# Two half-height matmuls side by side for each roll of a CIN kernel

### What does this kernel compute?

```python
# x: (256, 32, 64) float32 as batch b, field m, embedding d; W1 (64, 32, 32), W2 and W3 (64, 64, 32)
def layer(W, b, xk, x0):
    return einsum('ohm,bhd,bmd->bod', W, xk, x0) + b[None, :, None]
h1 = layer(W1, b1, x, x)
h2 = layer(W2, b2, h1, x)
h3 = layer(W3, b3, h2, x)
y = concatenate([h1, h2, h3], axis=1).sum(axis=2) @ W_out + b_out
```

### What was edited?

The matrix `rolls` had zero rows for the two kinds of squares, so half of the 128 rows of a roll added nothing. Now its lower 64 rows repeat the upper ones. The upper 64 rows serve the first 512 columns, from `stack`; the lower 64 rows serve the other 512, from a new tile `beside` whose partitions 64 to 127 hold x high and x low of these columns. Two transfers of 32x512 per chunk fill it. To make room, eight small setup tiles move into the second slot of `z`, and `x_all` keeps seven granules, the last of which is loaded over the first. In step with that the load of x two granules ahead comes after the copies to `x_rep` for two chunks.

```diff
-    rolls = np.concatenate([is_x & sums(col, row, t) for t in (CC, DD)], 1)
+    rolls = np.concatenate([sums(col, row, t) for t in (CC, DD)], 1)
...
-        x_all = sb("x_all", [P, GRANULES * COLS])
+        x_all = sb("x_all", [P, (GRANULES - 1) * COLS])
...
+        beside = sb("beside", [P, QUADS, BANK], F32R)
...
+        for_ac, for_ad = z[:, 1, 0, :], z[:, 1, 1, :]
...
-        setup = x_all[:, 3 * COLS:]
+        setup = x_all[:, 2 * COLS:]
...
+        def x_at(G):
+            return 0 if isinstance(G, int) and G == GRANULES - 1 else G * COLS
...
                     sp.dma_start(stack[FIELDS * k:FIELDS * (k + 1), g, :].bitcast(F32),
                                  parts[FIELDS * g:FIELDS * (g + 1), slot, k, :]).then_inc(stack_in[g], 16)
+                    if k < 2:
+                        sp.dma_start(beside[FIELDS * (k + 2):FIELDS * (k + 3), g, :].bitcast(F32),
+                                     parts[FIELDS * g:FIELDS * (g + 1), slot, k, BANK:]).then_inc(stack_in[g], 16)
...
-                if ahead:
-                    load_x(G + 2)
                 next_rep(0)
                 next_rep(1)
+                if ahead:
+
+                    load_x(G + 2)
...
-                pe.wait_ge(stack_in[g], 16 * KINDS * (G + 1))
+                pe.wait_ge(stack_in[g], 16 * STACKED * (G + 1))
                 if not first:
 
                     pe.wait_ge(LO[t], n)
-                for h in range(HALVES):
-                    mm = nc.tensor.matmul(sums[:, t, h, :], rolls[:, t, :],
-                                          stack[:, g, h * BANK:(h + 1) * BANK], start=True, stop=True)
+
+                up, down = slice(0, 2 * FIELDS), slice(2 * FIELDS, P)
+                nc.tensor.matmul(sums[:, t, 0, :], rolls[up, t, :], stack[up, g, 0:BANK], start=True, stop=True)
+                mm = nc.tensor.matmul(sums[:, t, 1, :], rolls[down, t, :], beside[down, g, :], start=True, stop=True)
```

More of the change, by code:

```diff
@@ L26 @@
 KINDS = 4
+STACKED = KINDS + 2
 MIX, MIX_HALF, EXCESS_C, EXCESS_D = range(4)
@@ L39, in constants @@
     row, col = np.arange(P)[:, None], np.arange(P)[None, :]
-    is_x, is_square = row < 2 * FIELDS, col >= 2 * FIELDS
+    is_square = col >= 2 * FIELDS
     def sums(index, fields, t):
@@ L88, in build @@
         x_sum = sb("x_sum", [P, GRANULES * BJ])
-        turns = sb("turns", [P, 4, P])
-        rolls_f = sb("rolls_f", [P, 2 * P])
+        for_ac, for_ad = z[:, 1, 0, :], z[:, 1, 1, :]
+        sym = for_ac[:, 0:4 * P].rearrange("p (s i) -> p s i", i=FIELDS)
+        rolls_f = for_ac[:, 4 * P:6 * P]
+        eight = for_ac[:, 6 * P:6 * P + FIELDS]
+        turns = for_ad[:, 0:4 * P].rearrange("p (t c) -> p t c", c=P)
+        w_sq = for_ad[:, 4 * P:6 * P].rearrange("p (t c) -> p t c", c=P)
+        low = for_ad[:, 6 * P:7 * P].rearrange("p (k m) -> p k m", m=FIELDS)
         rolls = sb("rolls", [P, 2, P], F32R)
@@ L98, in build @@
         v_rep = sb("v_rep", [UNITS, QUADS, FIELDS])
[L99 to L102, removed]
         w_hi = sb("w_hi", [P, TILES, P], F32R)
@@ L168, in build @@
         g_psum = acc[UNITS:P, :, 0:G_FIELDS * (FIELDS + 1)].rearrange("p a (b c) -> p a b c", c=FIELDS + 1)
+        def x_at(G):
+            return 0 if isinstance(G, int) and G == GRANULES - 1 else G * COLS
         def x_cols(G):
-            return x_all[:, bass.ds(G * COLS, COLS)]
+            return x_all[:, bass.ds(x_at(G), COLS)]
         def flat(t):
@@ L188, in rep @@
                     sp.dma_start(x_rep[FIELDS * k:FIELDS * (k + 1), g, :],
-                                 x_all[FIELDS * g:FIELDS * (g + 1), bass.ds(G * COLS, COLS)]).then_inc(rep_in[g], 16)
+                                 x_all[FIELDS * g:FIELDS * (g + 1), bass.ds(x_at(G), COLS)]).then_inc(rep_in[g], 16)
             def stack_kinds(G, g, slot):
@@ L197, in stack_kinds @@
                                  parts[FIELDS * g:FIELDS * (g + 1), slot, k, :]).then_inc(stack_in[g], 16)
+                    if k < 2:
+                        sp.dma_start(beside[FIELDS * (k + 2):FIELDS * (k + 3), g, :].bitcast(F32),
+                                     parts[FIELDS * g:FIELDS * (g + 1), slot, k, BANK:]).then_inc(stack_in[g], 16)
             sp.dma_start(w3_sb, W3.rearrange("o h m -> o (h m)")).then_inc(w3_in, 16)
             load_x(0)
-            sp.dma_start(rolls_f[:], rolls_in).then_inc(rolls_in_sb, 16)
+            sp.dma_start(rolls_f, rolls_in).then_inc(rolls_in_sb, 16)
             sp.wait_ge(x_in, 16)
@@ L229, in granule @@
                 sp.nop(nofuse=True)
+                next_rep(0)
+                next_rep(1)
                 if ahead:
                     load_x(G + 2)
-                next_rep(0)
-                next_rep(1)
                 next_stack(0)
@@ L385, in granule @@
                         for quad in range(QUADS):
-                            act.wait_ge(stack_in[quad], 16 * KINDS * (G + 1))
+                            act.wait_ge(stack_in[quad], 16 * STACKED * (G + 1))
                         x_high(G + 2, slot)
@@ L426, in _ @@
             dve.wait_ge(rolls_in_sb, 16)
-            nc.vector.tensor_copy(rolls[:].rearrange("p t c -> p (t c)"), rolls_f[:]).then_inc(rolls_ready, 1)
+            nc.vector.tensor_copy(rolls[:].rearrange("p t c -> p (t c)"), rolls_f).then_inc(rolls_ready, 1)
             dve.wait_ge(v_done, 1)
@@ L474, in _ @@
             dve.wait_ge(sym_done, 3)
-            nc.vector.tensor_reduce(eight[:], sym[:, 8:16, :].rearrange("p s i -> p i s"), AX_X, ALU.add).then_inc(sym_done, 1)
+            nc.vector.tensor_reduce(eight, sym[:, 8:16, :].rearrange("p s i -> p i s"), AX_X, ALU.add).then_inc(sym_done, 1)
             dve.wait_ge(sym_done, 4)
```

### What did one profiled run look like?

The page is one execution under the profiler, slowest core; times in us unless marked ns, Lnnn a source line. Parts: engine busy times, 40 slices in busy tenths (PEclk is TensorE's granted clock), DMA queues, the critical chain, the costliest instruction groups (busy, mean ns, idle before and its releaser), DMA issues.

```text
span 275.5 us, 3785 instructions
## 1 busy us (share of the span) xinstructions
PE 262.6 (95%) x1182; PEld 214.8 (78%) x1182; DVE 205.6 (75%) x197; ACT 212.9 (77%) x224; POOL 225.2 (82%) x122
## 2 busy tenths in 40 slices
PE   0999999889999999999999999999999999999996
PEld 0997787678888878887888788887888788888885
DVE  0067588758887788878886988878877888788782
ACT  0422679986779978898889888998889788878761
POOL 5020679999977999899989999899989998778880
PEclk9999999979999999999999999999999999999999
DMA  7979988098978827885688638882885378800000
GB/s 127 214 177 206 204 181 190 12 208 186 240 167 196 196 49 165 201 190 123 151 201 179 154 86 200 181 198 50 184 200 124 76 171 183 182 0 0 2 0 0
DMA packets 31854, 39.66 MB, mean 144 GB/s; under 512 B 23248, under 2 KB 23392, under 8 KB 31712
## 3 DMA queue, kind: packets, MB, share of 16 engines
q1 hardware_dynamic: 29168, 38.42, 62.7%
q10 hardware_dynamic: 2448, 1.05, 2.0%
q0 software_dynamic: 224, 0.01, 0.1%
HBM read 5.91 MB, written 0.00 MB: 21 GB/s over the span
## 4 chain that ended last, share of the span: by engine, by line
PE 85%; POOL 5%; DMA 3%; DVE 3%; ACT 2%; issue 1%; SPq 0%; ACTq 0%
PE acc L612 20%; PE acc L613 20%; PE acc L616 20%; PE sums L540 10%; PE acc L607 5%; PE acc L606 5%; POOL z_lo L274 3%; PE acc L558 3%; PE acc L549 3%; DMA x_all<-W 2%; DVE z L412 1%; POOL parts L262 1%; POOL parts L257 1%; DMA stack<-parts 1%; POOL z_hi L270 1%
## 5 line engine op out<-in xcount | busy, mean ns | idle before, releaser
L274 POOL TENSOR_TENSOR z_lo<-z,z_hi 128x1024 fp32r<-128x1024 f32 x64 | 154.7, 2417 | 33.9 <-ACT z_hi L330 31.0
L612 PE MATMUL acc<-z_hi,w_hi 128*128 128x512 f32 x256 | 101.9, 398 | 0.3 <-DVE w_lo L486 0.3
L417 DVE TENSOR_TENSOR z_lo<-sums,z_hi 128x1024 fp32r<-128x1024 f32 x64 | 78.1, 1220 | 31.9 <-ACT sums L324 31.7
L613 PE MATMUL acc<-z_hi,w_lo 128*128 128x512 f32 x256 | 101.6, 397 | 0.0
L323 ACT ACTIVATE z_hi<-sums 128x1024 fp32r<-128x1024 f32 x64 | 65.8, 1028 | 38.9 <-DVE z L412 38.9
L412 DVE TENSOR_TENSOR z<-sums,x_rep 128x1024 f32<-128x1024 f32 x64 | 78.0, 1218 | 14.6 <-PE sums L540 14.6
L616 PE MATMUL acc<-z_lo,w_hi 128*128 128x512 f32 x256 | 80.5, 395 | 0.0
L324 ACT ACTIVATE sums<-sums 128x1024 f32<-128x1024 f32 x64 | 65.5, 1024 | 0.0
L612 PEld LDWEIGHTS acc<-z_hi,w_hi 128*128 128x128 f32 x256 | 48.8, 191 | 11.5 <-DVE w_lo L486 0.6
L613 PEld LDWEIGHTS acc<-z_hi,w_lo 128*128 128x128 f32 x256 | 48.8, 191 | 11.1
L616 PEld LDWEIGHTS acc<-z_lo,w_hi 128*128 128x128 f32 x256 | 48.6, 190 | 11.0
(11 more groups left out here) (71 smaller groups left out, 112.0 us busy)
## 6 DMA issues: line engine op xcount, KB each, us to landing
x_rep<-x_all SPq DMA_DIRECT2D x128, 128.0 KB, 2.3
stack<-parts SPq DMA_DIRECT2D x128, 128.0 KB, 2.3
x_all<-x SPq DMA_DIRECT2D x8, 512.0 KB, 4.2
x_all<-W SPq DMA_DIRECT2D x1, 512.0 KB, 5.6
x_all<-W ACTq DMA_DIRECT2D x1, 512.0 KB, 9.1
x_all<-W ACTq DMA_DIRECT2D x1, 256.0 KB, 10.7
turns<-turns_in ACTq DMA_DIRECT2D x1, 256.0 KB, 10.5
rolls_f<-rolls_in SPq DMA_DIRECT2D x1, 128.0 KB, 10.5
```

The costliest lines, as they stand in the source:

```text
L274: nc.gpsimd.tensor_tensor(z_lo[:, s, t, :], z[:, s, t - AC, :], z_hi[:, s, t, :].bitcast(F32), ALU.subtract).then_inc(LO[t], 1)
L417: nc.vector.tensor_tensor(z_lo[:, s, t, :], flat(sums[:, t, :, :]), z_hi[:, s, t, :].bitcast(F32), ALU.subtract).then_inc(LO[t], 1)
L612: nc.tensor.matmul(out(h), w_hi[:, t, :], cut, start=start, stop=False)
L613: nc.tensor.matmul(out(h), w_lo[:, t, :], cut, start=False, stop=False)
```

### What were the times without the change?

| | before |
|---|---|
| median time of 3 runs | 276.48 us |
| profiled execution, its own time | 277.32 us |
| its span in the profile | 275.5 us |
| granted TensorE clock, mean | 0.993 |
| busy: PE, PE weight load | 262.6 us (95%), 214.8 us (78%) |
| busy: GpSimd, ScalarE, VectorE | 225.2 us (82%), 212.9 us (77%), 205.6 us (75%) |
| DMA packets, moved | 31854, 39.66 MB |

### What did the forecast say?

TensorE was taken to bound the kernel from about 60 us. Full overlap of the rolls' halves would save 14 us, GpSimd cut that to about 9 and weight loads to 5, giving 271.5 us, range 266.5 to 276.5.

### What happened to the run time?

Run time went up by 4.5%.

The changed kernel takes 289.02 us (median of 4 runs, 288.72 to 289.22) against 276.76 us of the kernel before (median of 4, 274.85 to 277.53). The ratio is 1.045, with a 95% interval of 1.0406 to 1.0494: slower by 12.3 us.

What follows compares the result with a forecast made beforehand.

Steps and rivals of the forecast that it cites:

- TensorE sets the pace from about 60 us: Main loop: TensorE busy without a gap from 60 to 240 us, 32 matmuls and 7.37 us per chunk.
- the early stretch gains nothing: Before about 60 us: the chain runs through setup and, from 37 to 50 us, GpSimd; a shorter roll brings nothing.
- Two loads of 0.19 us in a row, only partly hidden: Each roll: loads take 0.38 us, so it falls only from 0.46 to 0.38 us, saving 5 us in all.
- GpSimd, nearly as busy as TensorE, would cap the gain at some 9 us: Per granule of four chunks: GpSimd works 28.4 us against TensorE's 29.5, leaving about 9 us gain at best.
- The added transfers and the later load of x cost nothing: 64 added transfers of 64 KB, issued long ahead, counted as nothing; x still has a chunk or more to land.
- the 0.79 forecast: DMA share with the added transfers: expected near 0.79, up from 0.70.
- The strongest way to the other side: All 62 rolls: no overlap, height changes drain the array, 0.05 us each, 279.5 us; slower by over 1% given 0.10.

### Why was the prediction wrong?

The forecast was 271.5 us, in a range of 266.5 to 276.5, faster by over 1% with a chance of 0.63. The changed kernel takes 289.02 us against 276.76 us, ratio 1.045 (1.0406 to 1.0494).

**The main cause.** A roll is two matmuls of 512 columns, and the change made them half as high, 64 rows instead of 128, in a stream of 128-row matmuls. Each step from 128 to 64 rows and each step back costs 0.20 us beyond the 0.23 us that a matmul of 512 columns adds otherwise. A roll has two such steps, 0.40 us, and the overlap of its two halves gives back one matmul, 0.23 us. The net is 0.17 us lost per roll, 62 times at most 10.5 us of the 12.3 measured. Three runs show it. With full 128-row rolls put back and everything else kept, the kernel took 279.3 us beside 277.66 us of the kernel before (ratio 1.0068), so all but 0.7% of the 4.5% hangs on the form of these matmuls. With 64-row rolls one after the other in the kernel before, and nothing else changed, it took 297.23 us (ratio 1.0707): the height alone costs more than the whole change. With every pair of the changed kernel run twice in a row it took 301.67 us (ratio 1.0881). On the chain of work that ended last, a pair that follows a pair added 0.23 us there, against 0.63 us for a pair between 128-row matmuls.

**What the steps do.** In the trace of the changed kernel, the load of the weights for a roll's first half starts at 121.04 us, together with its matmul and 0.08 us before the modelled end of the matmul ahead. Between matmuls of equal height a load starts 0.23 us ahead of its matmul and is hidden. The Trainium skill, TensorEngine Tiling (Array Packing), "Key Properties", states that changing the tiling mode drains TensorE. The traces fit that and give the price in this stream, 0.20 us per change. How much of it is the wait for the matmul ahead, and how much the load of 0.18 to 0.19 us that is no longer hidden, no run separates.

Point by point:

- *TensorE sets the pace from about 60 us, and the early stretch gains nothing.* The first half is right: from 90 to 120 us it has no gap in either kernel, and starts 132 matmuls before and 124 after. In the early stretch nothing was gained either; by 62 us the changed kernel was 1.4 us behind.
- *Two loads of 0.19 us in a row, only partly hidden, would leave a roll at 0.38 us.* This is the step that failed: the sum held no term for the change of height on either side of a roll. That a load of 64x128 takes as long as one of 128x128 was right (188 ns). But the two loads don't queue: they start 0.01 us apart and run together. And they weren't partly hidden behind the matmul ahead; they began only 0.08 us before its end. I had taken the hiding of loads in the trace before, whose steady stretch has only steps between equal heights, for a rule of all steps. A roll with its effect on the next matmul is 0.63 us, where I had 0.38 and the kernel before has 0.46.
- *GpSimd, nearly as busy as TensorE, would cap the gain at some 9 us.* Not tested, since no kernel here made TensorE faster. GpSimd's busy time in 30 us of the steady stretch fell from 28.3 to 26.7 us, as the loop around it grew longer.
- *The added transfers and the later load of x cost nothing.* Nearly: with full rolls put back, the added transfers, the moved setup tiles and the later load of x together cost 1.6 us by the medians, 1.9 by the ratio of 1.0068. The queue issues eight more transfers before it asks for x of the second granule (39.10 us in the changed kernel instead of 33.49), and with full rolls put back the roll near 62 us starts 0.7 us later. Another 1.3 us grow over the rest of the span without any gap in TensorE: its matmuls follow one another a little more slowly, 259 in 60 us from 120 us on against 261. Which of the kept parts does that stays open. The DMA share of 0.81 was near the 0.79 forecast.
- *The strongest way to the other side: no overlap, and a drain of 0.05 us per roll, 279.5 us.* The 0.05 us rested on no row. A price of the change of height is there, but eight times as dear (0.40 us per roll), and the overlap is complete. The halves start 0.01 us apart and the second adds 0.00 us to the chain of work that ended last. The Trainium skill, TensorE: Matmul & The Clock Gate, "Why this matters for your kernels", puts the starts of matmuls in distinct row groups at most 4 ns apart; the trace's 0.01 us agrees as far as it resolves that.

The price of the change of height was in no row of the loop before, because nothing there changes height. The forecast should have carried that price as open, with a far wider range upward.

### What carries over to other kernels?

By these runs, two half-height matmuls side by side can pay off where they stand in longer stretches of their own height, since the second of a pair is free (0.00 us on the chain of work that ended last). Put singly between full-height matmuls, as here, they lose: a visit to the smaller height costs 0.40 us for the way in and out and wins back 0.23 us per pair. By these numbers (an estimate) a stretch needs two pairs to come out ahead, 2 x 0.23 saved against 0.40, and even then by only 0.06 us. Zero rows in a weight matrix cost nothing here in themselves: a 128-row matmul with half its rows zero cost 0.23 us, and in the same place two 64-row matmuls one after the other cost 0.40 us more than two of those.

### What did the runs show of the hardware?

- Each change between 128 and 64 rows added 0.20 us to the chain of work that ended last, in either direction, whether only the upper half was used or both. Matmuls right behind a change last 0.50 us in the records instead of 0.39 or 0.40.
- Loads of 64 rows into the upper and lower half of the array ran at the same time (121.04 and 121.05 us, 0.18 us each).
- In the kernel before, TensorE waited 2.16 us for copies until 55.92 us, and in the 4 us from 56 on its granted clock was 0.57 on the mean; there eight matmuls of 512 columns added 0.43 us each instead of 0.23. With 64-row rolls one after the other the wait at that place was 0.74 us, and the clock stayed at 1.00.
- In the kernel with every pair run twice, a 64-row load for the upper half started at 120.07 us while a 64-row matmul in the same upper half ran from 119.97 for 0.50 us. The Trainium skill, TensorE: Matmul & The Clock Gate, "The mechanism", says that loads overlap matmuls in flight only where the row group differs, and also that a load into the background weight buffer is pulled ahead. Here they overlap within one row group, in both heights (a 128-row load at 121.58 us during a 128-row matmul that ran from 121.48 for 0.50 us), and lose the overlap where the height changes.
